# Attention and mixture-of-experts layer on eight cores: layer norm with tokens on partitions, first expert weights loaded in the first block, routing groups at every item

## The diff under test

Layer norm: own tokens are normalised with tokens on partitions (ScalarE, in place, in up to 11 buffers), TensorE transposes them in float32 through four PSUM banks, ScalarE copies each bank to `s_xnT`, VectorE makes the scaled copy `s_x2c`, and GpSimd casts that to `s_x2T`. The load of transposed own tokens for `LN`, two of the three broadcasts and two wide VectorE operations are gone. The first own tokens are loaded ahead of the constants, and ScalarE's queue issues half of these. `v_w` is loaded after chunk 0 and not after chunk 3. Expert weights (three of the gate/up kind, two of the down kind) and the scan's first `L` are loaded at the end of the first block; for this the memory is laid out anew in the second and third block. The groups 2 to 15 stand ahead of items 1 to 14 and not of items 3, 6, ... 42.

```diff
-    s_xn += [Region(ar, at_vw + q * D, D).f32(D) for q in range(4)]
+    s_xn += [Region(ar, at_xc + q * D, D).f32(D) for q in range(8)]
+    NX = len(s_xn)
...
+    s_wg = [Region(ar, q, 4096).bf(8, 1024) for q in (at_w0, at_w1, at_w1 + 4096)]
+    s_wd = [Region(ar, at_wd + 2048 * q, 2048).bf(4, 1024) for q in range(2)]
+    s_L = Region(ar, 0, 4096).f32(4, 1024)
...
-    side = [(3 * (g + 1), ("R", g + 2)) for g in range(14)] + [(44, ("FB", 0))] + ...
+    side = [(g + 1, ("R", g + 2)) for g in range(14)] + [(44, ("FB", 0))] + ...
...  (first block, SyncE)
+            load_x(s, 0)
-            for tt, src in consts:
+            for tt, src in consts[0::2]:
...
+            s.wait_ge(S("up_pe"), 64)
+            s.wait_ge(S("pair_free"), turn["UP", UPS[-1]] + 1)
+            s.wait_ge(S("L_out"), 16 * 4)
+            for g in range(4):
+                s.dma_start(out=s_L[:, g, :], in_=L_d[g * 128:(g + 1) * 128, 0:1024]).then_inc(S(f"L_in{g}"), 16)
...  (GpSimd)
-                elif what == "LN" and i == 3:
-                    g.wait_ge(S("xn_act"), NO)
-                    g.dma_start(out=s_vw, in_=din["v_wT"]...).then_inc(S("vw_in"), 16)
+                elif what == "LN":
+                    g.wait_ge(S("x2_dve"), 8 * (i + 1))
+                    g.tensor_copy(s_x2T[:, :, i * 512:(i + 1) * 512], s_x2c).then_inc(S("x2T_set"), 1)
+                    if i == 0:
+                        g.dma_start(out=s_vw, in_=din["v_wT"]...).then_inc(S("vw_in"), 16)
...
+            g.wait_ge(S("r_pe"), 64)
+            for q in range(2):
+                g.dma_start(out=s_wd[q], in_=din["edown_w"][q, :, :]...).then_inc(S(f"wd_in{q}"), 16)
+            g.wait_ge(S("up_pe"), 64)
+            for q in range(3):
+                g.dma_start(out=s_wg[q], in_=din["egu_w"][q, :, :]...).then_inc(S(f"wg_in{q}"), 16)
...  (TensorE)
-                    for k in range(4):
-                        for m in range(3):
-                            n = 12 * i + 3 * k + m
-                            t.wait_ge(S("dg_act"), n + 1)
-                            t.matmul(pb[3 * (i % 2) + m][:, k * 128:(k + 1) * 128], s_onesf, s_dg[n % 6], ...)
+                    for k in range(4 * i, 4 * i + 4):
+                        t.wait_ge(S("dg_act"), k + 1)
+                        t.matmul(pb[5 * (i % 2)][:, (k % 4) * 128:(k % 4 + 1) * 128], s_onesf, s_dg[k % 6], ...)
+                elif what == "LN":
+                    t.wait_ge(S("xn_act"), 4 * (i + 1))
+                    for h in range(8):
+                        n = 8 * i + h
+                        if n >= 4:
+                            t.wait_ge(S("x2_dve"), n - 3)
+                        for k in range(4):
+                            mm = t.transpose(pb[1 + n % 4][:, k * 128:(k + 1) * 128],
+                                             s_xn[(4 * i + k) % NX][:, h * 128:(h + 1) * 128], c_ident[:, :])
+                        mm.then_inc(S("ln_pe"), 1)
...  (ScalarE, LN)
-                    a.copy(s_xnT[:, :, cols], s_xc[i % 2]).then_inc(S("xnT_act"), 1)
-                    a.wait_ge(S("x2_dve"), 8 * (i + 1))
-                    a.copy(s_x2T[:, :, cols], s_x2c).then_inc(S("x2_act"), 1)
+                    a.copy(s_bcs[i % 2], pb[5 * (i % 2)][:, :]).then_inc(S("s2_act"), 1)
+                    for h in range(8):
+                        n = 8 * i + h
+                        a.wait_ge(S("ln_pe"), n + 1)
+                        a.copy(s_xnT[:, h, cols], pb[1 + n % 4][:, :]).then_inc(S("xnT_act"), 1)
...  (VectorE, LN)
-                    v.tensor_tensor(x, x, wide[0], OP.mult).then_inc(chain, 1)
-                    v.tensor_tensor(x, x, wide[1], OP.add).then_inc(S("xnT_dve"), 1)
                     for h in range(8):
-                        v.scalar_tensor_tensor(s_x2c[:, h, :], x[:, h, :], norm_w[:, h:h + 1], pb[bk + 2][:, :], ...)
+                        v.scalar_tensor_tensor(s_x2c[:, h, :], pb[1 + n8 % 4][:, :], norm_w[:, h:h + 1], s_bcs[i % 2], ...)
...  (second block, GpSimd)
-            load_wg(g, 0)
-            load_wg(g, 1)
             g.wait_ge(S("gt_sb"), 2)
             gather(g, last, 0)
```

More of the change, by code:

```diff
@@ L237, in build_program @@
     s_dtin = A.bf(L)
+    at_xnT = A.off
     s_xnT = A.bf(8, L)
@@ L246, in build_program @@
     s_vw = A.bf(8, D)
+    at_xt = A.off
     s_xt = [A.bf(8, 256) for _ in range(4)]
@@ L299, in build_program @@
     s_wgu = [o.bf(8, 256) for _ in range(4)]
+    at_w1, at_w0, at_wd = at_xnT, at_x2c, at_xt
+    s_wg = [Region(ar, q, 4096).bf(8, 1024) for q in (at_w0, at_w1, at_w1 + 4096)]
+    s_wd = [Region(ar, at_wd + 2048 * q, 2048).bf(4, 1024) for q in range(2)]
+    s_L = Region(ar, 0, 4096).f32(4, 1024)
     o = Region(ar, at_vw, 4096)
@@ L318, in build_program @@
         main += [("DN", 8 * hf + k) for k in range(8)]
-    side = [(3 * (g + 1), ("R", g + 2)) for g in range(14)] + [(44, ("FB", 0))] + [(46 + k, ("F", k)) for k in range(NO)]
+    side = [(g + 1, ("R", g + 2)) for g in range(14)] + [(44, ("FB", 0))] + [(46 + k, ("F", k)) for k in range(NO)]
     side += [(1 + n // 2, ("T", divmod(n, NO))) for n in range(2 * NO)] + [(64, ("FW", 0))]
@@ L349, in store_ln, with load_x @@
             s.dma_start(out=xn2T_d.rearrange("(h p) t -> p h t", p=128)[:, :, cols], in_=s_x2c).then_inc(S("x2_out"), 16)
[L350 to L356, removed]
+        def load_x(s, i):
+            for k in range(4 * i, 4 * i + 4):
+                if k >= NX:
+                    s.wait_ge(S("ln_pe"), 8 * ((k - NX) // 4 + 1))
+                s.dma_start(out=s_xn[k % NX], in_=x_own[k * 128:(k + 1) * 128, :]).then_inc(S(f"x_in{k % NX}"), 16)
         def store_dn(s, k):
@@ L379, in _ @@
                 if what == "ST":
[L380 to L389, removed]
+                    if i:
+                        load_x(s, i)
                 elif what == "LN":
@@ L434, in _ @@
                         loaded += 1
-                elif what == "LN" and i == 3:
-                    g.wait_ge(S("xn_act"), NO)
-                    g.dma_start(out=s_vw, in_=din["v_wT"].rearrange("(c p) d -> p c d", p=128)).then_inc(S("vw_in"), 16)
+                elif what == "LN":
+                    g.wait_ge(S("x2_dve"), 8 * (i + 1))
+                    g.tensor_copy(s_x2T[:, :, i * 512:(i + 1) * 512], s_x2c).then_inc(S("x2T_set"), 1)
+                    if i == 0:
+                        g.dma_start(out=s_vw, in_=din["v_wT"].rearrange("(c p) d -> p c d", p=128)).then_inc(S("vw_in"), 16)
                 elif what == "DT" and i == 0:
                     g.wait_ge(S("x2_out"), 16 * 4)
-                    g.wait_ge(S("x2_act"), 4)
+                    g.wait_ge(S("x2T_set"), 4)
                     for u in range(4):
@@ L455, in _ @@
                             "p (c f) -> p c f", c=8)).then_inc(S(f"wgu_in{u % 4}"), 16)
+            g.wait_ge(S("r_pe"), 64)
+            for q in range(2):
+                g.dma_start(out=s_wd[q], in_=din["edown_w"][q, :, :].rearrange("(ic p) d -> p ic d", p=128)).then_inc(S(f"wd_in{q}"), 16)
+            g.wait_ge(S("up_pe"), 64)
+            for q in range(3):
+                g.dma_start(out=s_wg[q], in_=din["egu_w"][q, :, :].rearrange("(hc p) f -> p hc f", p=128)).then_inc(S(f"wg_in{q}"), 16)
         @block.tensor
@@ L466, in _ @@
                     if i >= 2:
-                        t.wait_ge(S("x2_dve"), 8 * (i - 1))
-                    for k in range(4):
-                        for m in range(3):
-                            n = 12 * i + 3 * k + m
-                            t.wait_ge(S("dg_act"), n + 1)
-                            t.matmul(pb[3 * (i % 2) + m][:, k * 128:(k + 1) * 128], s_onesf, s_dg[n % 6],
-                                     start=True, stop=True).then_inc(S("bc_pe"), 1)
+                        t.wait_ge(S("s2_act"), i - 1)
+                    for k in range(4 * i, 4 * i + 4):
+                        t.wait_ge(S("dg_act"), k + 1)
+                        t.matmul(pb[5 * (i % 2)][:, (k % 4) * 128:(k % 4 + 1) * 128], s_onesf, s_dg[k % 6],
+                                 start=True, stop=True).then_inc(S("bc_pe"), 1)
+                elif what == "LN":
[8 more added lines that the diff above has]
+                        mm.then_inc(S("ln_pe"), 1)
                 elif what == "R":
@@ L498, in _ @@
                         t.wait_ge(S("x2_dve"), 32)
+                        t.wait_ge(S("xnT_act"), 32)
                     free_pair(t, n)
-                    t.wait_ge(S("x2_act"), i + 1)
+                    t.wait_ge(S("x2T_set"), i + 1)
                     a, b = PAIR[n % 2]
@@ L507, in _ @@
                 elif what == "G":
-                    t.wait_ge(S("xnT_act"), 4)
+                    t.wait_ge(S("xnT_act"), 32)
                     t.wait_ge(S("x2_dve"), 32)
@@ L597, in _ @@
         def _(a):
+            for tt, src in consts[1::2]:
+                a.dma_start(out=tt[:, :], in_=src).then_inc(S("const_in"), 16)
             a.wait_ge(S("const_in"), 16 * NC)
@@ L607, in _ @@
```

(75 more changed lines are left out.)

## What the kernel has to compute

```python
xn  = layernorm(x)                         # over channels
out = x + attn(xn) + ffn(xn)

def attn(x):
    xn = rmsnorm(x, norm_w)
    v  = silu(xn @ v_w.T + v_b)
    mx = silu(s6(xn, ...))                 # selective scan over the sequence, 16 states
    ...                                    # gates, q/k, causal attention in one chunk of 2048, output

def ffn(x):                                # all 16384 tokens of the 8 cores, 64 experts
    shared = (silu(gu[:, :2048]) * gu[:, 2048:]) @ shared_down_w * sigmoid(x @ shared_gate_w)
    w, idx = top_k(softmax(x @ gate_w), 8)
    pos    = running count of each expert's tokens, over all tokens in order
    # a token whose pos is 512 or more is dropped by that expert
    # experts: silu(buf @ gate) * (buf @ up) @ down, weighted sum per token
```

## The kernel as it stood

| what | value |
|---|---|
| time, median of 3 runs (us) | 3361.41 (3346.08, 3361.41, 3524.5) |
| profiled execution: its time, and the span of its slowest core (us) | 3346.85, 3344.5 |
| busy over the span: PE, DVE, ACT, POOL | 77%, 67%, 50%, 20% |
| 50 to 200 us: PE busy, granted clock, DMA share | 26.1 of 150 us; 0.82, 0.53, 0.50; 0.67 to 0.69 |
| 400 to 500 us: PE busy, granted clock, DMA share | 58.63 of 100 us, 0.77, 0.72 |
| 500 to 600 us: the same | 77.66 of 100 us, 0.85, 1.02 |
| 600 to 700 us: the same | 95.47 of 100 us, 1.00, 0.51 |
| first matmul of an expert in the second block | at 948.80 us |

### Profiler output for the unedited kernel

The page is one execution under the profiler, slowest core; times in us unless marked ns, Lnnn a source line. Parts: engine busy times, 40 slices in busy tenths (PEclk is TensorE's granted clock), DMA queues, the critical chain, the costliest instruction groups (busy, mean ns, idle before and its releaser), DMA issues. The chain is left out here.

```text
span 3344.5 us, 42816 instructions; the slowest of 8 cores (3285.6 to 3344.5 us)
## 1 busy us (share of the span) xinstructions
PE 2571.3 (77%) x13713; PEld 1212.5 (36%) x13964; DVE 2237.5 (67%) x2930; ACT 1666.0 (50%) x2043; POOL 683.6 (20%) x628
## 2 busy tenths in 40 slices
PE   2146558899558899788888889987888865678787
PEld 2123224444224444344443444443444422233333
DVE  4375523431169999899999899998999952233333
ACT  3142220121057777677776777776777741224221
POOL 0000001000212222122222122221222100333222
PEclk9568778999779999999999999998999978799889
DMA  7755479642578999999999999999999958564453
GB/s 176 205 125 122 98 149 168 122 107 57 144 142 172 174 177 181 198 181 174 178 175 192 195 176 174 180 183 206 173 173 179 177 120 208 176 186 132 137 159 126
DMA packets 266609, 541.67 MB, mean 162 GB/s; under 512 B 33989, under 2 KB 51141, under 8 KB 266392
## 3 DMA queue, kind: packets, MB, share of 16 engines
q0 software_dynamic: 154496, 334.28, 57.5%
q1 hardware_dynamic: 59352, 108.16, 10.7%
q10 hardware_dynamic: 52544, 96.49, 8.3%
HBM read 717.62 MB, written 121.77 MB: 251 GB/s over the span
## 5 line engine op out<-in xcount | busy, mean ns | idle before, releaser
L1158 PE MATMUL psum<-ar 128*128 128x512 bf16 x4003 | 972.4, 382 | 192.9 <-DVE ar L1089 103.6
L1158 PEld LDWEIGHTS psum<-ar 128*128 128x128 bf16 x4096 | 378.8, 98 | 688.2 <-issue 311.8
L1012 PE MATMUL psum<-ar 128*128 128x512 bf16 x1975 | 527.7, 385 | 39.2 <-ACT ar L1020 31.5
L1039 POOL DMA_INDIRECT ar<-xn_own_d,ar x256 | 353.8, 1382 | 145.0 <-issue 76.8
L1020 ACT CAST ar<-psum 128x512 bf16<-128x512 f32 x512 | 298.4, 583 | 144.6 <-PE psum L1012 136.8
L1240 DVE TENSOR_TENSOR ar<-ar,psum 128x1024 f32<-128x1024 f32 x256 | 312.7, 1221 | 50.7 <-DVE ar L1234 50.7
L1068 ACT ACTIVATE ar<-ar,s_expA 128x1024 f32<-128x1024 f32 x256 | 294.1, 1150 | 77.0 <-ACT ar L1020 63.5
L1247 DVE TENSOR_TENSOR ar<-ar 128x1024 f32<-128x1024 f32 x256 | 313.7, 1225 | 19.2 <-DVE ar L1240 0.9
L1234 DVE TENSOR_TENSOR_SCAN ar<-ar 128x1024 f32<-128x1024 f32 x128 | 292.3, 2284 | 44.3 <-ACT ar L1068 44.3
L1228 DVE TENSOR_TENSOR ar<-ar,psum 128x1024 f32<-128x1024 f32 x256 | 311.0, 1215 | 2.6 <-PE psum L989 0.9
L1012 PEld LDWEIGHTS psum<-ar 128*128 128x128 bf16 x2048 | 200.4, 99 | 289.1 <-issue 62.5
(11 more groups left out here) (202 smaller groups left out, 2736.3 us busy)
## 6 DMA issues: line engine op xcount, KB each, us to landing
ar<-egu_w POOLq DMA_DIRECT2D x64, 2048.0 KB, 19.4
ar<-edown_w POOLq DMA_DIRECT2D x64, 1024.0 KB, 11.0
out_all<-ar ACTq DMA_DIRECT2D x256, 256.0 KB, 6.8
ar<-xr POOLq DMA_DIRECT2D x64, 512.0 KB, 13.2
ar<-x_own SPq DMA_DIRECT2D x32, 512.0 KB, 10.5
ar<-sgu_w POOLq DMA_DIRECT2D x32, 512.0 KB, 6.0
ar<-xr SPq DMA_DIRECT2D x8, 1024.0 KB, 24.0
xn2T_d<-ar SPq DMA_DIRECT2D x4, 2048.0 KB, 19.7
```

The source lines that it names most:

```text
L1012: mm = t.matmul(PO[:, :], s_eact[e % 2][:, i, sb * 128:(sb + 1) * 128], s_wd[e % 2][:, i, d * 512:(d + 1) * 512], start=(i == 0), stop=(i ...
L1039: g.indirect_dma_start(s_braw[ex % 2][:, sb, :], None, xn_own_d, IndirectOffsetOnAxis(s_gtT[:, gc:gc + 1], 0), bounds_check=last, oob_is_e ...
L1158: mm = t.matmul((PG, PU)[m][:, :], s_wg[ex % 3][:, h, m * 512 + ic * 128:m * 512 + (ic + 1) * 128], s_bufT[ex % 2][:, h, :], start=(h == 0 ...
```

## Measured

The kernel needs nearly the same time, 0.29% less.

The changed kernel took 3349.41 us (median of 20 runs, 3333.3 to 3603.74) beside 3351.12 us for the kernel before (20 runs, 3339.73 to 3530.94). The ratio is 0.9971, 95% interval 0.9957 to 0.9985, or about 10 us less (0.0029 x 3351); it leaves out the executions in which some cores ran at a lower granted clock, which is why the medians lie closer than the ratio says. The profiled execution took 3343.94 us, the span of its slowest core is 3341.5 us.

A forecast was written before the change was run, and what follows sets the result against it. TensorE's fixed order of items, held by different waits in each stage, was taken to bound the first block; 30 + 28 - 24 = 34 us less, and a few more, gave 3322 us, range 3262 to 3368.

The forecast's parts named there:

- 30 off the layer norm: Stage up to 208 us: dropping the transposed token copy and loading first tokens ahead of the constants saves 30 us.
- 28 off the boundary of the blocks: Between first and second block: with expert weights already there, only the first gather's own latency stays, 28 us less.
- 24 more for the routing: Table items and up-projections: nine more groups add 94 us, 45 and some 25 us come back, net 24 us slower.
- a few more: Unnumbered further saving beyond the summed 34 us, where the earlier weight loads leave room.
- 94 us: Table items: nine more with a group, each 12.4 us longer, less 2.0 us of matmuls it costs anyway.
- 45 us of waits for the groups' transfers: Up-projections: they get back the 45.3 us that groups there wait for transfers.
- 25 us of slow matmuls: Up-projections: some 25 us, an estimate, returned from matmuls at lower clock (0.77 and 0.85 granted, 400 to 600 us).
- the strongest way to the other side: Layer norm gains nothing as groups' loads hold TensorE; routing loses 49, boundary gains 28: 3382 us; slower given 0.06.

## Looking back

### Why the prediction was wrong

The prediction was 3322 us, 39 us less than 3361 us: 30 off the layer norm, 28 off the boundary of the blocks, 24 more for the routing, and "a few more". The measured change is about 10 us. Faster was right and 3349 us lies inside the range, but the gain is a quarter of what was forecast. Stages are told here as means of the 8 cores and single waits as those of the slowest core; the table stage runs from the first `XP` matmul to the first `UP` matmul.

- **The main cause of the small gain is the new place of the routing groups.** The layer norm and the block boundary gained 9.0 + 24.7 = 33.7 us, and the routing took 86.3 - 62.5 = 23.8 us of it back. With the groups alone put back at every third item the kernel took 3315.15 us, 0.9893 of the kernel before, where the whole change gave 0.9971. This loss was forecast; what the forecast missed is the layer norm, told below.
- **The routing was predicted right in mechanism and in its net, but the net is partly luck.** The prediction said that a group among table items makes TensorE wait for VectorE, that nine more such items cost 94 us beyond the groups' own matmuls, and that `UP` gets back 45 us of waits for the groups' transfers and 25 us of slow matmuls: 24 us net. Measured were +86.3 us in the table stage and -62.5 us in `UP` and `DN`, 23.8 us net. But some 20 us of both are the groups' own matmuls, which only moved. Without them, on core 3, the table stage grew by 85.7 - 19.4 = 66 us and not 94, and `UP` and `DN` shrank by 65.9 - 21.7 = 44 us and not 70: the waits for transfers came back as forecast (44.2 us), but 5.3 us went to a new wait for weights, and the matmuls of `UP` gained 5.7 us and not 25. Two errors of some 27 us cancel. The 25 us were read from 400 to 600 us, where the first 58 us (on core 0, from which they were read) still belong to the table stage; why a group cost less than forecast there stays open.
- **That VectorE's order makes the wait** was tried by putting the two table steps of an item ahead of its group: the stage shrank from 329.7 to 307.6 us, the wait ahead of the first table step of an item with `V` from 6.8 to 2.1 us in one such item. The rest is not all explained by that order; with it changed, waits for the groups' transfers rose from 2.6 to 14.8 us.
- **The step that failed is the term of the layer norm: 30 us forecast, 9.0 measured.** The prediction named the cause, that the other cores' tokens and `v_w` now queue behind the first chunk, and called it the strongest way to the other side, but it gave no working for the 30 us and put no number on that wait. The tokens that came late were not other cores' but those of the first group, the core's own: their loads were issued at 73.0 us and not at 21.7, and TensorE stood 35.3 us for them. VectorE stood with it (41.3 us for the same group), and chunk 2's statistics are behind the group in its order too. With the first group's loads issued ahead of the layer norm, and no byte fewer, the first `XP` came at 180.1 us, 32.6 us ahead of the kernel before (212.7), and the kernel took 0.9907 of its time. So 30 us was about the value of the new layer norm without that wait, and the late loads ate 23.6 us of it.
- **The boundary (end of `DN` to the first expert matmul) was right: 28 us forecast, 24.7 measured.** The first gather no longer queues behind two weight loads; TensorE's wait for it fell from 40.8 to 6.7 us. Some of that reappears because the tables are waited for longer (18.1 us instead of 12.1 in the longest wait). With the weights back in the second block the wait was 35.1 us and the boundary 20 us longer, the kernel by its times some 14 us slower. The Trainium skill, page "DMA: Bandwidth & Descriptors", section "SWDGE vs HWDGE vs iDMA", says that only one queue is allocated for the transfers that GpSimd issues; the trace fits that, as the eight gathers issued behind two 2 MB weight loads landed only 36.5 us (median) after issue. No run keeps these loads and changes their order alone.
- **"A few more" were not there.** The prediction added them for room that the earlier weight loads leave; but from the first expert matmul on the second block took 1782.8 us before and 1783.0 after, and the third 586.6 and 591.7.

### What to carry to other kernels

Where every engine walks one list in order, moving work earlier in the list moves its waits to whatever stands behind it: look at which engine pair has to answer each other across the new neighbours, not at whether the transfers fit. When a new wait is put on a queue ahead of a load (here GpSimd's wait for a chunk ahead of the first group's tokens), follow the consumer of that load in each engine's order before counting the gain. A change of several parts is best judged stage by stage, with instructions that both kernels have as marks; its total can be near nothing while its parts are worth 9 to 86 us each.

### What the runs showed that was not expected

- In each pair of neighbouring cores (0 and 1, 2 and 3, 4 and 5, 6 and 7), the core that began its experts later also took longer over the second block: 9 to 21 us of some 1780, in all 24 pairs of the six profiled executions. Before, core 3 started at 946.1 us and took 1788.1 us, core 2 at 929.8 us and 1774.8 us; after, core 2 was the later (934.6 us, 1788.8 us) and core 3 the faster (926.0 us, 1771.6 us). Why was not tried. It does not alone decide which core is slowest: in all six executions that was core 0, which also took 601 to 611 us over the third block, where the means of the cores are 587 to 598. The Trainium skill, page "HBM Reference", section "Specifications (TRN2)", says that the two cores of a pair share one domain's memory bandwidth; that does not say why the later core loses, and no run here shows that memory is the cause.
- Issuing half of the constants on a second queue, with the first tokens ahead of them, did not bring them earlier: TensorE waited 21.3 us for the load of `gate_w`, the last constant, before and 24.7 us after.
